# All value products of a quad in one slot of the attention pipeline

**Trace summary.** How to read it: one execution, slowest core, us unless ns; L and a number is a source line. 1 busy time by engine, 2 the same in 40 slices (tenths; PEclk the granted TensorE clock), 3 DMA queues, 4 the chain that set the end, 5 groups by cost and what they waited for, 6 DMA issues and landing times.

```text
span 2706.8 us, 60017 instructions
## 1 busy us (share of the span) xinstructions
PE 2387.6 (88%) x18363; PEld 1333.4 (49%) x18363; DVE 1816.2 (67%) x7946; ACT 1688.7 (62%) x2796; POOL 1792.2 (66%) x2141
## 2 busy tenths in 40 slices
PE   1599999999989778999999999988999999999888
PEld 1244444444448654444454544544444444444677
DVE  2778888888842236766767767767888888887222
ACT  1277777787754433655656556556777777876434
POOL 7488989889555554454444545656889898884454
PEclk9999999999989889999999999999999999999889
DMA  2234434353326666566564655523344343431675
GB/s 70 65 92 102 92 92 106 80 109 83 84 101 195 190 191 133 111 126 121 109 135 108 131 120 114 118 61 77 73 100 95 85 107 80 109 87 48 190 212 187
DMA packets 232049, 303.81 MB, mean 112 GB/s; under 512 B 26020, under 2 KB 194410, under 8 KB 222512
## 3 DMA queue, kind: packets, MB, share of 16 engines
q1 hardware_dynamic: 218752, 269.58, 42.6%
q0 software_dynamic: 12544, 29.47, 3.2%
q10 hardware_dynamic: 432, 0.92, 0.1%
HBM read 216.16 MB, written 86.86 MB: 112 GB/s over the span
## 4 chain that ended last, share of the span: by engine, by line
PE 57%; issue 10%; DVE 10%; ACT 6%; DMA 5%; POOL 4%; SPq 3%; DVEq 0%; POOLq 0%; ACTq 0%
PE ps_pv L1261 13%; PE ps_max L1239 13%; PE ps_scores L1221 10%; DVE masked L1517 6%; PE ps_mix L1134 5%; PE ps_mix L1140 4%; PE ps_scores L1224 4%; DMA qstack<-mT 3%; PE ps_scores L1309 3%; ACT probs L902 3%; PE ps_mix L1130 3%; PE ps_scores L1319 2%; SPq L538 2%; DMA out<-probs,targets 1%; ACT rot L927 1%
## 5 line engine op out<-in xcount | busy, mean ns | idle before, releaser
L1517 DVE CUSTOM_DVE_ANT_0 masked<-ps_max,con 128x512 bf16<-128x512 f32 (+3 forms) x3072 | 1394.6, 487 | 456.8 <-PE ps_max L1239 432.4
L902 ACT ACTIVATE probs<-ps_scores 128x1024 f32<-128x1024 f32 x960 | 972.6, 1019 | 408.3 <-PE ps_scores L1224 237.8
L1239 PE MATMUL ps_max<-kstack,qstack 112*128 112x512 bf16 (+3 forms) x3072 | 771.1, 306 | 79.7 <-DVE mx L1517 74.5
L694 POOL TENSOR_SCALAR_AFFINE_SELECT probs<-probs 128x512 f32<-128x512 f32 x768 | 479.3, 639 | 403.4 <-ACT probs L902 401.7
L1221 PE MATMUL ps_scores<-qstack,kstack 113*128 113x512 bf16 (+3 forms) x3072 | 671.9, 301 | 58.3 <-ACT probs L902 43.0
L1261 PE MATMUL ps_pv<-probs,vones 128*18 128x512 f32 (+3 forms) x6144 | 529.8, 440 | 11.4 <-POOL probs L694 11.4
L1239 PEld LDWEIGHTS ps_max<-kstack,qstack 112*128 112x128 bf16 x3072 | 259.0, 99 | 544.3 <-DVE mx L1517 399.2
L1221 PEld LDWEIGHTS ps_scores<-qstack,kstack 113*128 113x128 bf16 x3072 | 280.5, 98 | 210.4 <-ACT probs L902 43.5
L1224 PE MATMUL ps_scores<-qrope,krope 128*128 128x512 bf16 (+3 forms) x1024 | 271.7, 300 | 0.0
L1517 DVE DVE_READ_ACCUMULATOR2_ANT mx<- 128x1 f32 x3072 | 252.7, 82 | 0.0
L1261 PEld LDWEIGHTS ps_pv<-probs,vones 128*18 128x18 f32 x6144 | 123.3, 97 | 239.9 <-issue 199.5
(11 more groups left out here) (156 smaller groups left out, 3029.9 us busy)
## 6 DMA issues: line engine op xcount, KB each, us to landing
probs<-wexp_dram SPq DMA_DIRECT2D x76, 578.0 KB
kstack<-k_dram SPq DMA_DIRECT2D x576, 64.0 KB
tok<-sorted_dram SPq DMA_DIRECT2D x76, 257.0 KB, 4.2
q_dram<-qparts SPq DMA_DIRECT2D x48, 384.0 KB, 2.7
k_dram<-kparts SPq DMA_DIRECT2D x48, 384.0 KB, 2.7
qstack<-q_dram SPq DMA_DIRECT2D x96, 192.0 KB
qstack<-r_dram SPq DMA_DIRECT2D x64, 256.0 KB
kstack<-r_dram SPq DMA_DIRECT2D x64, 256.0 KB
```

The costliest lines, as they stand in the source:

```text
L694: last = pool.affine_select(out=v, in_=v, compare_op=ALU.is_ge, fill=0.0, base=0, pattern=[[0, 4], [1, P]], channel_multiplier=-1)
L902: act.activation(probs[quad % 2][:, piece, :], ps_scores[c % 2][:, :], ACT.Exp, scale=s["scale"])\
L1239: last = pe.matmul(ps[:, k * width:(k + 1) * width], qstack[par][0:s["krows"], h + k, i * P:(i + 1) * P], kstack[par][0:s["krows"], h + k, ...
L1517: last = dve.tensor_tensor_reduce(masked[n % 2][:, k * width:(k + 1) * width], ps_max[n % 2][:, k * width:(k + 1) * width], const("mask")[ ...
```

**Timings so far.**

| | before |
|---|---|
| time, median of three runs | 2706.3 us (2702.87 to 2708.57) |
| profiled execution, its own time | 2708.48 us |
| its span | 2706.8 us |
| TensorE busy | 2387.6 us (88%) |
| VectorE busy | 1816.2 us (67%) |
| ScalarE busy | 1688.7 us (62%) |
| GpSimd busy | 1792.2 us (66%) |
| value products (L1261) | 6144 instructions, 529.8 us |

**Task.**

```python
x = x + 0.5 * ffn(layernorm(x))     # latent attention (16 heads of 8) + one of 4 experts for each token
x = x + attn(layernorm(x))          # scores get one more term, shared by the heads (q_rope, k_rope)
x = x + 0.5 * ffn(layernorm(x))
# in all three attentions:
scores = jnp.where(causal, scores, -jnp.inf)
w = softmax(scores, axis=-1)
out = jnp.einsum('bhqk,bhkd->bqhd', w, v)
```

**Modification.**

`PV_SLOT` names, relative to the first slot of a quad, the slots of the three pieces of its value products. All three pieces go to the third of these slots. The same tuple feeds `spread_maxima`: by its formula the chunks of the first half in an FFN attention (slots 2 to 11) change from 3, 1, 1, 3, 4, 4, 0, 1, 3, 2 to 6, 1, 1, 2, 2, 6, 1, 1, 1, 1.

```diff
-PV_SLOT = (5, 6, 7)
+PV_SLOT = (7, 7, 7)
 AV_SLOT = 8 + CHUNKS
```

**Estimate beforehand.** TensorE was taken to bound the attention stages; saved entries against waits for VectorE left a net loss of 45 us over 128 FFN quads, with the MLA stage about cancelling, giving 2742 us, range 2680 to 2805.

**After the run.** Slower: a run takes 10.4% more time than it did.

| | before | after |
|---|---|---|
| time, median | 2707.4 us (2702.87 to 2711.69, four runs) | 2984.7 us (2978.21 to 2987.67, four runs) |
| ratio | | 1.1038, 95% interval 1.1013 to 1.1063 |
| span of the traced execution | 2706.8 us | 2976.5 us |
| TensorE busy | 2387.6 us | 2415.6 us |
| span less TensorE busy | 319 us | 561 us |

The kernel takes 277 us more. The time of a sequence is the distance between starts of the same mix matmul (mix: transposes and projections) in the timeline, over seven to nine sequences: (618.47 - 219.12) / 8 for the FFN attention after. The MLA sequences before vary, and another mix matmul gives 48.1 us for them. The excess is 7.0 us in each of 32 FFN sequences and 4.1 us in each of 16 MLA sequences, about 290 us by this count.

What follows compares the result with a forecast made beforehand.

Steps and rivals of the forecast that it cites:

- The gain: Value products, all 192 quads: two of three entries saved, 0.2 to 0.4 us in a quad, 40 to 75 us.
- The loss to VectorE: Behind the block of value products, three maxima chunks make TensorE wait for VectorE perhaps 1 us a quad, part already there.
- the net loss of 0.35 us in each FFN quad: FFN attentions: loss less gain, 0.35 us in each of 128 quads, 45 us.
- loss and gain about cancelling in the MLA attention: MLA attention: with VectorE 70% busy, loss and gain about cancel.
- ScalarE may starve a little: Exponentials during the block: ScalarE, with two score tiles, may starve a little; no size given.
- The way to the other side: Attention stages: VectorE's and ScalarE's slack absorbs the bunching, saved entries stay, about 2660 us; faster by over 0.2% given 0.24.

**Why the prediction was right in direction and far too small.**

**Main cause.** The kernel became 277 us slower because the change bunches TensorE's work. TensorE's stream is cut into slots; the change puts the value products (probabilities times values) of a quad, that is four heads, into one slot in place of three, and it also gathers the maxima chunks, products whose row maxima VectorE takes, into fewer slots. Other engines that lived on a steady feed starve and then stand in TensorE's way. Two parts of the loss are shown by edits. The first is runs of maxima chunks that wait for VectorE: with one chunk put back behind each piece of value products, in the same slot, the kernel took 97 us less (2887.5 us), and TensorE's wait for VectorE ahead of maxima fell from 229.4 to 91.5 us. The second is ScalarE's exponentials, which get no scores during the block and are late afterwards: with 896 of 1024 columns of them left out in every sequence of a stage but its first, in the kernel before and in the changed one alike, the change costs 183 us in place of 277. Much of that second part reaches TensorE through the copies that ScalarE makes behind an exponential: TensorE's waits for the copies of maxima and values rose from 2.0 to 114.1 us with the change and fell to 23.0 us with the short exponentials. The two add up: with both edits the change costs 85 us. The cause of these 85 us is open. The trace shows waits of TensorE that the kernel before lacks or has much smaller (40.5 us for the one-hot of the routing, 21.4 and 20.1 us for the maxima's copy and the normalised heads), which no run took away.

**The gain was about as forecast, by the trace alone.** The forecast was 40 to 75 us for two entries into value products saved in each quad. The value products' busy time fell by 69.5 us, and a quad's 32 instructions took 2.28 us from start to next start, where the three pieces had taken 0.98, 0.99 and 0.55 us, 2.52 us together. No run has the gain without the loss. The Trainium skill ("TensorEngine Tiling (Array Packing)", Key Properties) has a rule that a change of the tiling mode drains TensorE. The shorter stream agrees with it, though no run here separates a drain from other costs of the entry.

**The loss to VectorE was named rightly, and its size was about right.** The forecast put TensorE's wait behind the block at perhaps 1 us in a quad, part of it there already. It rose from 74.5 to 229.4 us, 155 us over 192 quads, 0.8 us in each. The mechanism was seen rightly too: two tiles between the engines, and a run of chunks that overtakes VectorE. But the forecast wanted VectorE idle through an undivided block ahead of the run. The runs of chunks suffice: with the chunks dealt out as in the change but the value products left in three slots, TensorE waited 220.7 us for VectorE and the kernel took 179 us more than before. So does the block: with the chunks dealt out as before, TensorE still waited 214.2 us.

**The step that failed is the net loss of 0.35 us in each FFN quad, with loss and gain about cancelling in the MLA attention.** Measured from the time of a sequence, it was 1.8 us in an FFN quad, (49.9 - 42.9) / 4, and 1.0 us in an MLA quad, (51.9 - 47.8) / 4. In the MLA attention VectorE's 70% share was taken as slack enough. A mean share says nothing on a run: with the chunks dealt out as in the change, and nothing else, an MLA sequence took 52.4 us, the whole of the loss there; by the kernel's formula up to seven of a half's 22 chunks then stand in one slot of that attention, where the forecast counted five or six. In the FFN attentions the sum lacked terms. Its own two, with the sizes that the trace shows (0.81 us of waits less 69.5 / 192 = 0.36 us of value products), give 0.45 us in a quad and 85 us over all 192, and the kernel lost 277 us. A slip is smaller: 45 us on 2706.3 us is 2751 us and not the 2742 us that was forecast.

**"ScalarE may starve a little" was a clause without a price.** Over the whole span its exponentials waited 409.4 us for scores of the FFN attentions (158.2 before), up to 6.0 us at a time; in the slot with the block 6.6 us lie between one start of scores and the next. With most of the exponentials' work left out in both kernels, the change cost about 95 us less (183 us).

**The mix steps were not in the sum at all.** The transposes and projections share one PSUM tile, and each waits until ScalarE or VectorE has taken the one before. In the kernel before, a piece of value products stood ahead of such a step and covered that. In the emptied slots, which also have fewer maxima chunks, nothing as long does: the waits for two of ScalarE's copies rose from about 2 to 114 us (49 us with the chunks dealt out as before, 14 us with the value products left in three slots), and with these copies done ahead of the exponential the kernel took 75 us less. This overlaps with the 95 us of the exponentials, since both edits take away much the same waits; how far is not measured, as no run has both.

**The way to the other side** (slack takes up the bunching, about 2660 us) did not happen: VectorE's and ScalarE's shares fell, but their idle time grew where nothing was ready for them (VectorE's ahead of maxima, for want of a chunk, from 432.4 to 647.4 us), and the work that was pushed back met TensorE later.

**What to carry to other kernels.**

A long stretch of one engine's work is also cover: before moving it, list what runs on the other engines beneath it, in the slot that it leaves as well as in the one that it enters, and price each of them. With two tiles between TensorE and VectorE, mean shares of 70% and 82% were no slack here; look at the longest stretch without a feed and the longest run behind it. Where work must stand together, try the feeds of the other engines between its pieces: that alone was worth 97 us here.

**What the runs showed of the hardware that was not expected.**

In a variant with all value products of a quad in one slot, but the maxima chunks dealt out to the slots as in the kernel before, a wait of 1.96 us for VectorE, in a stretch of the FFN attention, was followed by matmuls at half clock. Timeline of TensorE, and windows with the columns of PE, PEld, DVE, ACT, POOL busy, granted clock, DMA share, GB/s:

```profile
395.17 0.39 PE L1239 MATMUL ps_max<-kstack,qstack 112*128 112x256 bf16 x2
397.52 0.61 PE L1239 MATMUL ps_max<-kstack,qstack 112*128 112x256 bf16 x2 [1.96 <-DVE mx L1517]
...
400.47 1.06 PE L1221 MATMUL ps_scores<-qstack,kstack 113*128 113x512 bf16 x2
```

```profile
394.00:396.00 2.00, 1.24 (x8) 0.34 (x5) 2.00 (x6) 2.00 (x4) 2.00 (x4) 1.00 0.00 0
396.00:398.00 2.00, 0.48 (x2) 0.13 (x2) 2.00 (x8) 2.00 (x10) 1.82 (x3) 0.76 0.00 0
398.00:400.00 2.00, 2.00 (x9) 1.78 (x8) 0.93 (x6) 0.07 (x1) 1.97 (x3) 0.50 0.19 66
400.00:402.00 2.00, 2.00 (x13) 1.39 (x13) 0.93 (x8) 1.12 (x3) 1.81 (x4) 0.50 0.31 111
...
404.00:406.00 2.00, 2.00 (x30) 0.78 (x32) 0.82 (x4) 1.02 (x1) 1.80 (x3) 1.00 0.56 160
```

In the two stretches of 2 us up to 398 us TensorE was busy for 1.24 and 0.48 us. The granted clock was 0.50 behind it, 1.2 GHz, and was back at 1.00, 2.4 GHz, for 404 to 406 us. The two score matmuls took 1.06 us in place of 0.60. The same followed waits of 1.83, 1.98 and 1.95 us at the same place in three neighbouring sequences, each time with a granted clock of 0.50 in a stretch of 2 us behind the wait. Over 140 to 620 us this kernel's clock was 0.94, against 1.00 in the kernel before and 0.99 in the change. That fits its FFN sequence, which is longer than the change's own (50.7 against 49.9 us) though TensorE was idle for less of this stretch (78.5 against 92.1 us).
